# Residual rebuilt from its norm, six attention tiles in a ring, roots on GpSimd: two stages of a fused two-layer network

### Which function is being tuned?

```python
x = L0_attn_x
# --- layer 0 ---
xn = _layernorm(x)
s = _L0_attn_ref(xn, ...)
g = _silu(_L0_ffn_ref(xn, ...))      # two inner layers of local attention and feed-forward
x = x + s * g
# --- layer 1 ---
xn = _layernorm(x)
s = _L1_attn_ref(xn, ...)
g = _silu(_L1_ffn_ref(xn, ...))
x = x + s * g

def _L1_ffn_ref(x, ...):
    gf = _global_net(x.mean(axis=1, keepdims=True), ...)   # gelu, gelu, sigmoid
    out = x
    for _ in range(3):
        tf = _coupling_net(out, ...)                       # gelu, gelu, gelu, sigmoid
        coupling = 0.1 + adaptive_range * (0.7 * gf + 0.3 * tf - 0.5) * 2.0
        out = out + coupling * _twist(out)
    return out
```

### Which lines change?

In the last feed-forward the norm is written in place over x1, in the ring of four; x1 is no longer stored. The attention's tile is loaded again as soon as x1 of two tiles earlier is formed. GpSimd takes the roots (a power of -0.5, and one of 0.5 that is kept, with the mean, in `ms`). In the output stage x1 is rebuilt on GpSimd from the norm that lies in SBUF; s1 has a ring of six tiles, which share memory with the gate's weights; GpSimd adds the residual for tiles 0 to 11, VectorE for 12 to 15; the sigmoids become tanh with half the argument; silu runs on four tiles at a time behind the matmul layers' activations; the small vectors are loaded a stage earlier, and the gate's matmuls move from step 0 to step 1.

```diff
@@ stage_ffn_ffn, combine_sync, gpsimd, part, combine_vector
             def residual(t):
                 if t >= 4:
-                    e.wait_ge(S["xn"], t - 3)
-                    e.wait_ge(S[f"st{t % 4}"], 16 * (t // 4))
+                    e.wait_ge(S["xb"], t - 3)
+                    e.wait_ge(S["ac"], t - 3)
+                    e.wait_ge(S[f"sn{t % 4}"], 16 * (t // 4))
                 e.dma_start(out=R[t % 4][:], in_=io["xN"][t * 128:(t + 1) * 128, :]).then_inc(S[f"xl{t % 4}"], 16)
...
                 if t >= 2:
-                    u = t - 2
-                    e.wait_ge(S["x1"], u + 1)
-                    e.dma_start(out=io["x1_o"][u * 128:(u + 1) * 128, :], in_=R[u % 4][:]).then_inc(S[f"st{u % 4}"], 16)
-                    e.wait_ge(S["xb"], t - 1)
-                    e.wait_ge(S["ac"], t - 1)
-                    e.wait_ge(S[f"sn{b}"], 16 * (t // 2))
+                    e.wait_ge(S["x1"], t - 1)
                 e.dma_start(out=s0t[b], in_=io["s_i"][rows, :]).then_inc(S[f"sx{b}"], 16)
                 e.dma_start(out=x0t[b], in_=io["x_i"][rows, :]).then_inc(S[f"sx{b}"], 16)
                 if t + 2 < NT:
                     residual(t + 2)
...
+                def root(t):
+                    e.wait_ge(S["var"], t + 1)
+                    if t >= 2:
+                        e.wait_ge(S["xn"], t - 1)
+                    gp.done(e.tensor_scalar(ve[t % 2][:], ms[:, 2 * t + 1:2 * t + 2], 1e-5, None, ALU.add))
+                    e.wait_ge(gp.sem, gp.n)
+                    e.tensor_tensor(rt[t % 2][:], ve[t % 2][:], mhalf[:], ALU.pow).then_inc(S["rt"], 1)
+                    gp.done(e.tensor_tensor(ms[:, 32 + t:33 + t], ve[t % 2][:], phalf[:], ALU.pow))
+
+                root(0)
                 for t in range(NT):
+                    if t + 1 < NT:
+                        root(t + 1)
                     e.wait_ge(S["xn"], t + 1)
-                    e.dma_start(out=io["xn_o"][t * 128:(t + 1) * 128, :], in_=s0t[b]).then_inc(S[f"sn{b}"], 16)
+                    e.dma_start(out=io["xn_o"][t * 128:(t + 1) * 128, :], in_=R[t % 4][:]).then_inc(S[f"sn{t % 4}"], 16)
...
-                            e.activation(rt[(t - 1) % 2][:], mv[(t - 1) % 2][:, 1:2], AF.Sqrt, bias=epsv[:]).then_inc(S["rt"], 1)
...
-                    dv.done(e.reciprocal(rt[b][:], rt[b][:]))
-                    e.wait_ge(dv.sem, dv.n)
-                    e.tensor_scalar(s0t[b], R[u % 4][:], mv[b][:, 0:1], rt[b][:], ALU.subtract, ALU.mult).then_inc(S["xn"], 1)
+                    e.tensor_scalar(R[u % 4][:], R[u % 4][:], ms[:, 2 * u:2 * u + 1], rt[b][:], ALU.subtract, ALU.mult).then_inc(S["xn"], 1)
@@ stage_l1ffn, sync and the new gpsimd
-            for t in range(NT + 1):
-                b = t % 2
-                if t < NT:
-                    if t >= 2:
-                        e.wait_ge(S["y"], t - 1)
-                        e.wait_ge(S[f"st{b}"], 16 * (t // 2))
-                    for dst, n in ((s1t, "s1_i"), (x1t, "x1_i")):
-                        e.dma_start(out=dst[b][:], in_=io[n][t * 128:(t + 1) * 128, :]).then_inc(S[f"l{b}"], 16)
-                if t:
-                    e.wait_ge(S["y"], t)
-                    e.dma_start(out=io["y"][(t - 1) * 128:t * 128, :], in_=x1t[1 - b][:]).then_inc(S[f"st{1 - b}"], 16)
...
+            def load(f):
+                e.dma_start(out=s1t[f % SR], in_=io["s1_i"][f * 128:(f + 1) * 128, :]).then_inc(S[f"l{f % SR}"], 16)
+            e.wait_ge(S["gm"], 4)
+            for f in range(SR):
+                load(f)
+            for f in range(NT):
+                if f < 12:
+                    e.wait_ge(S["y"], f + 1)
+                else:
+                    e.wait_ge(S["yd"], f - 11)
+                e.dma_start(out=io["y"][f * 128:(f + 1) * 128, :], in_=s1t[f % SR]).then_inc(S[f"st{f % SR}"], 16)
+                if f >= 1 and f - 1 + SR < NT:
+                    e.wait_ge(S[f"st{(f - 1) % SR}"], 16 * ((f - 1) // SR + 1))
+                    load(f - 1 + SR)
...
+        def gpsimd(e):
+            def restore(f):
+                if f >= 2 and f < 14:
+                    e.wait_ge(S["y"], f - 1)
+                elif f >= 14:
+                    e.wait_ge(S["yd"], f - 13)
+                e.wait_ge(S[f"x{f // 4}"], 64)
+                e.tensor_scalar(x1t[f % 2][:], xa[:, f * D:(f + 1) * D], ms[:, 32 + f:33 + f], ms[:, 2 * f:2 * f + 1],
+                                ALU.mult, ALU.add).then_inc(S["xr"], 1)
+            restore(0)
+            restore(1)
+            for f in range(NT):
+                if f < 12:
+                    e.wait_ge(S["xr"], f + 1)
+                    e.wait_ge(S["dz"], f + 1)
+                    e.tensor_tensor(s1t[f % SR], s1t[f % SR], x1t[f % 2][:], ALU.add).then_inc(S["y"], 1)
+                if f + 2 < NT:
+                    restore(f + 2)
@@ stage_l1ffn, tensor
-                        if i == 0 and m >= 4:
+                        if i == 1 and m >= 4:
@@ stage_l1ffn, scalar and vector
-                    e.activation(tf[:], ps_tf[:], AF.Sigmoid, bias=b4v[:]).then_inc(S["a4"], 1)
+                    e.activation(tf[:], ps_tf[:], AF.Tanh, bias=b4h[:], scale=0.5).then_inc(S["a4"], 1)
                 n0 = (i - 2) * 4
+                if i == NQ + 1:
+                    for t in range(4):
+                        silu(n0 - 4 + t)
                 for m in range(2, ND):
                     if i < NQ:
                         gelu1(i, m)
...
-                    if 6 <= i < 10 and m >= 4:
+                    if i >= 6 and m >= 4:
                         scaled(n0 + m - 4)
-                if i >= 10:
-                    for t in range(4):
-                        scaled(n0 + t)
-                        if t:
-                            e.wait_ge(S["of"], n0 - 32 + t)
-                            e.activation(ut[(t - 1) % 2][:], ut[(t - 1) % 2][:], AF.Silu).then_inc(S["sl"], 1)
-                    e.wait_ge(S["of"], n0 - 32 + 4)
-                    e.activation(ut[1][:], ut[1][:], AF.Silu).then_inc(S["sl"], 1)
...
+                if i in (10, 11, NQ + 1):
+                    for t in range(4):
+                        silu(n0 + t)
...
+            def finish(f):
+                e.wait_ge(S["sl"], f + 1)
+                e.wait_ge(S[f"l{f % SR}"], 16 * (f // SR + 1))
+                e.tensor_tensor(s1t[f % SR], s1t[f % SR], ut[f % 4][:], ALU.mult).then_inc(S["dz"], 1)
+                if f >= 12:
+                    e.wait_ge(S["dz"], f + 1)
+                    e.wait_ge(S["xr"], f + 1)
+                    e.tensor_tensor(s1t[f % SR], s1t[f % SR], x1t[f % 2][:], ALU.add).then_inc(S["yd"], 1)
...
+                if q >= 9:
+                    for t in range(4):
+                        finish((q - 9) * 4 + t)
```

More of the change, by code:

```diff
@@ L857, in stage_ffn_attn, with stage_ffn_ffn @@
         M.end()
-def stage_ffn_ffn(nc, io, pfx, pool, HT, identb, last):
+def stage_ffn_ffn(nc, io, pfx, pool, HT, identb, last, ms):
     NH = 22
@@ L866, in stage_ffn_ffn @@
         M = Mem(nc, ctx, pfx, ["ldv", "cst", "ga", "ge", "act", "om", "xl0", "xl1", "xo", "xb", "tp", "he", "st0", "st1",
-                               "sl", "x1", "dv", "var", "rt", "xn", "sx0", "sx1", "eps", "xl2", "xl3", "st2", "st3"],
-                pool, ["w2l"] + [f"w1{i}" for i in range(WB)] + (["sn0", "sn1", "ac", "gst"] if last else []))
+                               "sl", "x1", "dv", "gp", "var", "rt", "xn", "sx0", "sx1", "xl2", "xl3"],
+                pool, ["w2l"] + [f"w1{i}" for i in range(WB)] + (["sn0", "sn1", "sn2", "sn3", "ac", "gst"] if last else []))
         S = M.sem
@@ L887, in stage_ffn_ffn @@
             acc = gball[:].bitcast(F32)
-            epsv = M.sb("epsv", [128, 1])
+            mhalf, phalf = M.sb("mhalf", [128, 1]), M.sb("phalf", [128, 1])
             bst = M.sb("bst", [128, 12])
-            mv = [M.sb(f"mv{i}", [128, 2]) for i in range(2)]
+            ve = [M.sb(f"ve{i}", [128, 1]) for i in range(2)]
             rt = [M.sb(f"rt{i}", [128, 1]) for i in range(2)]
@@ L936, in combine_sync @@
                     residual(t + 2)
[L937 to L941, removed]
         def gpsimd(e):
@@ L950, in gpsimd @@
             if last:
+                gp = Tick(S["gp"])
+                gp.done(e.memset(mhalf[:], -0.5))
+                gp.done(e.memset(phalf[:], 0.5))
                 e.wait_ge(S["act"], NH * 4)
-                e.memset(acc, 0.0).then_inc(S["eps"], 1)
+                gp.done(e.memset(acc, 0.0))
+                def root(t):
[7 more added lines that the diff above has]
+                root(0)
                 for t in range(NT):
-                    b = t % 2
+                    if t + 1 < NT:
+                        root(t + 1)
                     e.wait_ge(S["xn"], t + 1)
-                    e.dma_start(out=io["xn_o"][t * 128:(t + 1) * 128, :], in_=s0t[b]).then_inc(S[f"sn{b}"], 16)
-                    if t == 0:
-                        e.wait_ge(S["eps"], 2)
-                    else:
```

(121 more changed lines are left out.)

### What does the profiler show before the change?

How to read it: one execution, slowest core, us unless ns; L and a number is a source line. 1 busy time by engine, 2 the same in 40 slices (tenths; PEclk the granted TensorE clock), 3 DMA queues, 4 the chain that set the end, 5 groups by cost and what they waited for, 6 DMA issues and landing times. The chain is left out here.

```text
span 3873.7 us, 53468 instructions; the slowest of 8 cores (3855.5 to 3873.7 us)
## 1 busy us (share of the span) xinstructions
PE 3201.5 (83%) x19724; PEld 1383.8 (36%) x19724; DVE 1324.3 (34%) x1894; ACT 1941.4 (50%) x2213; POOL 230.6 (6%) x223
## 2 busy tenths in 40 slices
PE   2999999999876677589999678589997579989983
PEld 1333333333222234234444235234443234445441
DVE  5332333233218451812222461722234420112435
ACT  3899999999980357111112357121123313114564
POOL 1000000000000330000000330000001110000000
PEclk9999999999998878799999887789999789999996
DMA  8000000000002300562212300562225450122016
GB/s 224 14 9 10 1 9 9 9 1 1 1 1 93 63 10 12 163 120 38 39 55 104 74 12 5 165 121 39 39 76 178 163 97 1 44 91 95 1 42 198
DMA packets 73746, 235.04 MB, mean 61 GB/s; under 512 B 10776, under 2 KB 15256, under 8 KB 71704
## 3 DMA queue, kind: packets, MB, share of 16 engines
q1 hardware_dynamic: 57976, 155.34, 12.3%
q0 software_dynamic: 15520, 76.29, 10.1%
HBM read 214.56 MB, written 76.02 MB: 75 GB/s over the span
## 5 line engine op out<-in xcount | busy, mean ns | idle before, releaser
L354 ACT ACTIVATE p_at<-p_ps_s,p_m8v 128x1024 bf16<-128x1024 f32 x1024 | 1030.6, 1311 | 2.0 <-PE p_ps_s L294 1.8
L978 PE MATMUL p_ps<-HT,p_w 128*128 128x512 bf16 (+1 forms) x2816 | 613.4, 380 | 24.0 <-DMA p_w<-f_w 24.0
L294 PE MATMUL p_ps_s<-p_qz,p_kT 64*128 64x512 bf16 x2048 | 402.0, 380 | 72.1 <-ACT p_at L354 38.0
L978 PEld LDWEIGHTS p_ps<-HT,p_w 128*128 128x128 bf16 (+1 forms) x2816 | 273.1, 97 | 363.8 <-issue 32.9
L1017 ACT ACTIVATE p_gball<-p_ps,p_b1v 128x512 bf16<-128x512 f32 (+1 forms) x176 | 120.7, 687 | 481.2 <-PE p_ps L978 481.2
L998 PE MATMUL p_ps<-p_w2sb,p_acts 128*128 128x512 bf16 (+1 forms) x1408 | 330.8, 390 | 3.7 <-DVE p_acts L1061 3.7
L1061 DVE SCALAR_TENSOR_TENSOR p_acts<-p_ps,p_b1v,p_gball 128x512 bf16<-128x512 f32 (+1 forms) x176 | 131.8, 750 | 511.5 <-ACT p_gball L1017 511.5
L294 PEld LDWEIGHTS p_ps_s<-p_qz,p_kT 64*128 64x128 bf16 x2048 | 126.5, 92 | 274.7 <-issue 274.7
L568 PE MATMUL p_ps_qk<-p_wqkv,HT 128*128 128x512 bf16 x512 | 165.1, 406 | 66.1 <-DMA p_wqkv<-f_wqkv 66.1
L279 PE MATMUL p_ps_p<-HT,p_w 128*128 128x512 bf16 x512 | 192.3, 395 | 17.9 <-DMA p_w<-l_w_qkv 14.5
L304 PE MATMUL p_ps_av<-p_at,p_vsb 128*32 128x512 bf16 x2048 | 205.0, 390 | 0.4 <-ACT p_at L354 0.4
(11 more groups left out here) (214 smaller groups left out, 3524.0 us busy)
## 6 DMA issues: line engine op xcount, KB each, us to landing
p_w<-f_w POOLq DMA_DIRECT2D x44, 512.0 KB, 5.1
p_qf<-s_xr SPq DMA_DIRECT2D x62, 256.0 KB, 4.4
s_xr<-p_sq SPq DMA_DIRECT2D x62, 256.0 KB, 2.9
p_xt<-s_xr SPq DMA_DIRECT2D x24, 512.0 KB, 4.2
p_w2sb<-f_w POOLq DMA_DIRECT2D x2, 5632.0 KB, 40.7
p_xt<-x SPq DMA_DIRECT2D x16, 512.0 KB, 4.8
s_xr<-p_xn POOLq DMA_DIRECT2D x16, 512.0 KB, 5.6
s_s<-p_otile SPq DMA_DIRECT2D x16, 512.0 KB, 2.7
```

Of the source, the lines that this page charges most:

```text
L294: m = e.matmul(ps_s[hp][:, i * 512:(i + 1) * 512], kT[b][r:r + 64, kt * 128:(kt + 1) * 128], qz[b][hp][r:r + 64, qc * 512:(qc + 1) * 512], ...
L354: e.activation(at[s % RING][:, hp * 1024:(hp + 1) * 1024], ps_s[hp][:], AF.Exp, bias=m8v[:], scale=float(32 ** -0.5)).then_inc(S["ex"], 1)
L978: m = e.matmul(ps[n % 3][0:sz, h * 512:(h + 1) * 512], wb[:, h * 1024 + k * 128:h * 1024 + k * 128 + sz], hT[k][:, tc * 512:(tc + 1) * 512 ...
```

### What were the times without the change?

| what | us |
|---|---|
| time, median of 3 runs | 3874.71 (3874.39 to 4044.02) |
| the profiled execution's own time | 3875.21 |
| its span, slowest of 8 cores | 3873.7 |
| PE busy in the span | 3201.5 |
| ACT busy | 1941.4 |
| DVE busy | 1324.3 |
| POOL (GpSimd) busy | 230.6 |
| PE busy in 3000 to 3100 (second product of the last feed-forward) | 53.86 of 100 |
| granted TensorE clock in that stretch | 0.79 |
| PE busy in 3550 to 3650 (steps of the output stage) | 97.48 of 100 |
| PE busy in 3800 to 3874 (its end) | 14.79 of 74 |

### Faster or slower?

The kernel now needs 2.6% less time.

The changed kernel takes 0.974 of the time before (95% interval 0.9712 to 0.9768). The executions compared took 3769.6 and 3773.51 us, against 3867.51 to 3874.71 before; the median of 3815.55 us over all four executions holds two (3857.59 and 4094.13 us) in which the cores of one die ran at a lower clock, and these are left out. The profiled execution took 3769.6 us, its span is 3768.0 us on the slowest core.

What follows compares the result with a forecast made beforehand. The prediction held that buffer rings waiting for a store, then a load, bound both changed stages, not an engine. It summed 3875 - 75 - 35 - 7 to about 3758 us, range 3730 to 3792.

Steps and rivals of the forecast that it cites:

- 75 us in the last feed-forward: Last feed-forward: tiles starting every 15 to 16 us fall to TensorE's 10.5 us; sixteen tiles at about 4.8 us less.
- 35 at the end of the output stage: Output stage's end, steps included: six buffers loaded early take waits, stores and loads off the path, saving 35 us.
- 7 at its start: Output stage's start: 7 us saved, where TensorE waited 5.70 us for the gate's weights.
- the store alone: Last feed-forward: the loop of storing the norm, reloading the same buffer, multiplying and normalising closes once a tile.
- the table switches: Last feed-forward: ScalarE loses its table switches, which were not what it waited for; no separate gain counted.
- The roots: Last feed-forward: roots moved to GpSimd cost it little beside its add of 2.36 us a tile.
- The feared way to the other side: Residual's wait keeps the feed-forward's 15 us loop, and GpSimd ends the output stage later: about 3885 us; no separate chance.
- The output stage's rings: Output stage's end: each pair of tiles pays a 5.90 us store and 5.83 us load; six buffers remove these.
- two such steps: Output stage: TensorE waits 12.98 us behind the silu chain of step ten, as two steps do; these waits leave.
- the last step's arithmetic: Output stage's end: what stays is GpSimd's add and restore, about 4.5 us a tile, and one last store.

### Why was the prediction right, and where a term was off?

The forecast was 3758 us in a range of 3730 to 3792, as a gain of 75 us in the last feed-forward, 35 at the end of the output stage and 7 at its start. The time was 3770 to 3774 us, a ratio of 0.974. The traces give 76.9, 18.0 and 10.3 us.

- **The main cause: the load of the attention's tile no longer waits for the norm to be stored, copied and added.** Before, the norm was written over the tile that held the attention's output, so each reload waited for the norm and for its three readers; tiles stood 15.2 us apart in the mean, up to 16.28, of which TensorE worked 10 to 12. With the norm in the ring of x1 instead, tiles stand 10.36 us apart and TensorE is busy 100 of 100 us. With only these waits put back into the changed kernel, the tiles stand 15.5 us apart in the mean and the kernel takes 0.9933 of the time before instead of 0.974: 75 of the 101 us gained are gone. That is the step that the forecast named, and its size of 75 us was right: 76.9 us in the traces, some 3 of them from an earlier stretch. The forecast named the store alone as what the reload waits for; GpSimd's add of the same tile ended within 0.2 us of it, and no run separates the two.
- **The work that left was not what counted.** In the run with the waits put back, x1's store and ScalarE's table switches stayed away, and yet the tiles fell back to 15.5 us. With the roots back on ScalarE, which brings its table switches back, TensorE stayed busy 99.47 of 100 us and the tiles 10.36 us apart; the kernel took 0.978 of the time before, in an interval (0.970 to 0.986) that holds the change's 0.974. The forecast said that the table switches were not what ScalarE waited for.
- **The roots are not as small as forecast.** It put them at little beside GpSimd's add of 2.36 us a tile; the three single-column operations took 41.0 us for sixteen tiles, 2.6 us a tile. That cost nothing here, as GpSimd was busy 54 of 100 us, but in the run with the waits put back they stand ahead of the store and the add, which can make its tiles a little slower than the old 15.2 us.
- **The feared way to the other side**, that the residual's load waits for a store ahead of the next loads in the same queue, did not bind, but not by much: the load issued at 2971.53 was used at 2980.47 without a wait, while the residual itself was late three times, by 1.6 us in all. The pace is TensorE's. The other half of that rival, an output stage that ends later because of GpSimd's restores and adds, did not come: the stage took 379.0 us instead of 407.4, though GpSimd did cost it time.
- **The output stage's rings: right mechanism.** Six tiles loaded ahead took every store and load but the last store off the chain at the end. With the ring cut to two, the kernel takes 0.9877 of the time before, 53 us more than the changed kernel, and VectorE waits 74.8 us for loads. Part of that belongs to this ring's queue, where each load stands behind a store that waits for GpSimd's add of the tile before.
- **The mis-sized term: 35 us at the end measured 18.** The forecast counted GpSimd's restore and add by their own time (4.5 us a tile; they took 1.44 and 2.50) and took VectorE's work beside them as unchanged. But VectorE's operations on two tiles in SBUF stood still while GpSimd's ran: 0.48 us became up to 2.58, and the sixteen operations of a group of four tiles took 3703.36 - 3687.19 = 16.2 us instead of the 6.4 (3694.76 to 3701.17) that they took with GpSimd silent. Without GpSimd's work in this stage they all took 0.47 to 0.49 us and the stage was 23.4 us shorter in the traces (25 us by the ratios of the kernel's time), more than the 17 us that were missing. The Trainium skill, page "SBUF — State Buffer", section "Who interferes with whom", has the rule: a VectorE instruction with two SBUF inputs contends with a GpSimd instruction that reads SBUF, the contention is an exclusive lock, and the order of issue decides which of the two blocks. The trace agrees: two operations issued 0.23 us behind an add of 2.50 us took 2.96 us and ended after it, and 0.87 us without one. An operation with only one input in SBUF and the other in PSUM was not held up in the trace before: there VectorE's add of a PSUM and an SBUF tile started at 2962.38, inside GpSimd's add (2962.21, 2.37 us), and took its usual 1.22 us.
- **Two of three long waits went.** TensorE's waits for ScalarE behind the silu chain were 12.98, 12.81 and 16.94 us in the last three steps before; after, they are 1.20, 1.04 and 14.75. The forecast spoke of two such steps and of the last step's arithmetic as what stays. In that last step ScalarE scales four tiles ahead of the activations that TensorE needs, and each scaling waits for a product of VectorE's. With GpSimd silent the wait is 9.19 us, so GpSimd is behind 5.6 us of it; that the rest comes from this order of ScalarE's work is read from the timeline, and no run tested it.
- **The start gave 10.3 us where 7 were forecast.** Two things changed there, and no run separates them. The small vectors arrive a stage earlier (ScalarE's first activation waited until 3474.52 for them, 8 us after TensorE began; now it waits for TensorE alone), and the gate's matmuls no longer wait 5.70 us for their weights.

### What carries over to other kernels?

When tiles come slower than any engine works, look for a buffer that is reused across a store and a load: here the time between the last readers of a buffer and its next use set the pace, and writing the result elsewhere was worth more than removing work. List all readers: lifting one wait does nothing while another ends at the same time. Before moving elementwise work to GpSimd, look at what VectorE does in the same microseconds: where it reads two tiles from SBUF, as in the output stage here, add GpSimd's time to VectorE's instead of counting it beside. A ring, the batch that reads it and the order of the queue that fills it belong together: products in fours on a ring of two, each load behind a store, were slower than the old order.

### What did the runs show that was not expected?

VectorE's 256-column operations stretched from 0.48 to 2.58 us beside GpSimd, and in the last feed-forward one normalisation, which reads a single tile from SBUF, took 2.29 us instead of 0.81, started at 3020.71 while GpSimd's add of 3020.09 ran until 3022.44. GpSimd took 0.54 to 1.55 us for a power of a single column; with two of them and a small add, the roots of a tile took 2.6 us, more than its add of a whole tile (2.36). Tanh between two Gelus loads no table here: with tanh in the sigmoid's place, and silu on four tiles at a time, the output stage has 6 table loads where it had 32, each of 1283 ns. The Trainium skill, page "ScalarE: Activation LUTs", section "What ACT_TABLE_LOAD costs", gives about 1283 ns for the load itself; the trace agrees. In the steady steps this brought nothing: they take 25.18 us in both traces, since TensorE sets them.
